# Shared expert of the last two chunks moved behind the last row tile

## What was changed

Chunks 6 and 7 lose their places at row tiles T2 + 24 and T2 + 27. TensorE does them behind the loop over the row tiles, and ScalarE does their gelu and copies behind its last store of results, interleaved with the last norms. VectorE's program is the same.

```diff
             result_at(c, n)
-        step_at("shared", (T2 + 24, 6), (T2 + 27, 7))
...
                 for c in JOINTS[n] if n in JOINTS else beside2["shared"][n]:
                     ups += [("hs", c * FC + f) for f in range(FC)]
                     downs.append(("sh", c))
+        for c in range(CHUNK0[NP] - 2, CHUNK0[NP]):
+            ups += [("hs", c * FC + f) for f in range(FC)]
+            downs.append(("sh", c))
...
             for n in range(NTOT - 1, NTOT + LAG):
                 for g in results_at(n):
                     store_pair(g)
-            for c in range(CHUNK0[NP] - 2, CHUNK0[NP]):
-                last_norm(c)
-                out_store(c)
+            c = CHUNK0[NP] - 2
+            shared_gelu(c)
+            shared_copy(c)
+            shared_gelu(c + 1)
+            last_norm(c)
+            shared_copy(c + 1)
+            out_store(c)
+            last_norm(c + 1)
+            out_store(c + 1)
...
                 for g in turned_at(n):
                     pair_transpose(g)
+            for c in range(CHUNK0[NP] - 2, CHUNK0[NP]):
+                shared_up(c)
+                shared_down(c)
```

## The computation

```python
logits = x_flat @ gate_w.T                      # 4096 rows, 8 experts
top_w, sel = jax.lax.top_k(softmax(logits), 2)  # two experts for each row
h = gelu(einsum('th,ehf->tef', x_flat, W1) + b1)
y = einsum('tef,efh->teh', h, W2) + b2
out = einsum('teh,te->th', y, combine)          # weighted by the row's two shares
sh = gelu(x_flat @ sW1 + sb1)                   # shared expert: every row
out = out + sh @ sW2 + sb2
x = x + layernorm(out)
```

## Baseline

| | before |
|---|---|
| median of 3 runs | 628.57 us (626.63 to 630.61) |
| the profiled execution | 631.2 us, its span 629.5 us |
| busy, share of the span | PE 76%, DVE 54%, ACT 39%, POOL 34% |
| chain of waits, by engine | PE 54%, DVE 30%, issue 6%, ACT 5%, POOL 2% |
| mean granted TensorE clock | 0.849 |

### Profiler output for the unedited kernel

The page is one execution under the profiler, slowest core; times in us unless marked ns, Lnnn a source line. Parts: engine busy times, 40 slices in busy tenths (PEclk is TensorE's granted clock), DMA queues, the critical chain, the costliest instruction groups (busy, mean ns, idle before and its releaser), DMA issues.

```text
span 629.5 us, 13017 instructions
## 1 busy us (share of the span) xinstructions
PE 480.2 (76%) x4432; PEld 402.4 (64%) x4432; DVE 338.7 (54%) x1358; ACT 244.9 (39%) x668; POOL 212.4 (34%) x235
## 2 busy tenths in 40 slices
PE   2589899885947856248789899789998999998600
PEld 2376677344937846225787698684798977997500
DVE  4973821326892993666656445656254730147434
ACT  1424431243211200331656366256554654655402
POOL 3000000007777775005037040374076500076071
PEclk9658999995977987557789999799998999997955
DMA  8590000060000001405434256262175842684211
GB/s 244 152 282 2 1 1 1 0 267 2 4 1 3 4 2 45 125 2 184 132 122 145 72 166 179 84 192 89 30 225 167 243 128 84 190 253 138 73 52 46
DMA packets 75777, 65.04 MB, mean 103 GB/s; under 512 B 10161, under 2 KB 60602, under 8 KB 75714
## 3 DMA queue, kind: packets, MB, share of 16 engines
q1 hardware_dynamic: 52290, 47.64, 25.6%
q0 software_dynamic: 6656, 8.44, 4.7%
q10 hardware_dynamic: 16768, 8.13, 4.4%
HBM read 41.63 MB, written 22.55 MB: 102 GB/s over the span
## 4 chain that ended last, share of the span: by engine, by line
PE 54%; DVE 30%; issue 6%; ACT 5%; POOL 2%; DMA 1%; SPq 1%; POOLq 0%; ACTq 0%; DVEq 0%
PE PS L1808 10%; PE PS L1819 9%; PE PS L1780 5%; DVE oht L1134 4%; PE PS L1791 4%; DVE onehot L1154 3%; PE PS L1692 2%; PE PS L1645 2%; PE PS L1515 2%; PE PS L1563 2%; POOL yg L631 2%; DVE sh L1342 2%; DVE st L1202 2%; PE PS L1695 2%; PE PS L1745 1%
## 5 line engine op out<-in xcount | busy, mean ns | idle before, releaser
L855 ACT ACTIVATE gT<-PS,biasT 128x128 f32<-128x128 f32 x368 | 103.6, 367 | 70.9 <-PE PS L1808 70.9
L603 POOL DMA_INDIRECT gathered<-scores,idx x80 | 81.2, 1015 | 116.0 <-DMA scores<-dstage 91.9
L1808 PE MATMUL PS<-xsT,w1t 128*128 128x128 f32 x736 | 106.5, 293 | 14.9 <-issue 8.2
L1808 PEld LDWEIGHTS PS<-xsT,w1t 128*128 128x128 f32 x736 | 97.1, 206 | 19.0 <-issue 18.8
L631 POOL DMA_INDIRECT yg<-result,pos_i x64 | 60.9, 952 | 126.0 <-DMA result<-yt 68.0
L1819 PE MATMUL PS<-w,gT 128*128 x736 | 100.3, 282 | 0.5 <-ACT gT L855 0.5
L619 POOL DMA_INDIRECT sorted<-X,pos_i x64 | 64.5, 1007 | 106.4 <-DVE pos_i L1305 87.3
L1819 PEld LDWEIGHTS PS<-w,gT 128*128 128x128 f32 x736 | 93.1, 199 | 1.0 <-issue 0.9
L1332 DVE COPY yt<-PS 128x256 f32<-128x256 f32 (+1 forms) x48 | 19.7, 412 | 80.2 <-PE PS L1819 77.1
L1692 PE MATMUL PS<-qkp,oht 128*128 128x32 bf16 x1152 | 37.2, 179 | 0.0
L1325 DVE COPY xsT<-PS 128x256 f32<-128x256 f32 (+1 forms) x48 | 19.4, 408 | 31.4 <-PE PS L1799 31.1
(11 more groups left out here) (276 smaller groups left out, 754.9 us busy)
## 6 DMA issues: line engine op xcount, KB each, us to landing
w1t<-in_L_ffn_W_dram SPq DMA_DIRECT2D x92, 256.0 KB, 3.0
xs<-sorted SPq DMA_DIRECT2D x44, 128.0 KB, 3.1
result<-yt ACTq DMA_DIRECT2D x44, 128.0 KB, 2.8
scores<-dstage SPq DMA_DIRECT2D x8, 512.0 KB, 2.6
sorted<-zeros SPq DMA_DIRECT2D x2, 1472.0 KB, 12.8
x<-in_L_attn_dense_dram SPq DMA_DIRECT2D x4, 512.0 KB, 6.8
w<-in_L_ffn_W_dram SPq DMA_DIRECT2D x8, 256.0 KB
out_dram<-fin ACTq DMA_DIRECT2D x8, 256.0 KB, 2.3
```

The lines of the kernel that those rows point to most:

```text
L603: pool.indirect_dma_start(gathered[:, j:j + 1], None, table, bass.IndirectOffsetOnAxis(ap=idx[:, j:j + 1], axis=0))\
L855: i = act.activation(gT[:, n % 3, f, :], PS[:, up_bank("tile", n), f * P:(f + 1) * P], ACT.Gelu, bias=biasT[:, f, n:n + 1])
L1808: m = pe.matmul(PS[:, up_bank("tile", n), f * P:(f + 1) * P], w1t[:, n % WS, f * P:(f + 1) * P], xsT[:, g % 2, n - PAIRS[g][0], :], start= ...
```

## On the chip

New time over old: 0.972, so faster.

The kernel is faster: 610.68 us median (609.01 to 613.47) against 629.17 us (626.63 to 630.61) for the kernel before, four runs of each. The ratio is 0.972, 95% interval 0.9685 to 0.9754, that is 15.5 to 19.8 us of 629.17.

The account below looks back on a forecast made before the run. The prediction took TensorE's gapless stream of row tiles as the bound; taking out chunks 6 and 7, 8.3 us each, gave 628.6 - 16.6 = 612 us. It predicted 612.5 us, 8 times in 10 between 609.5 and 618.

Parts of the forecast that it names:

- the term: In TensorE's stream ahead of the last row tile: removing chunks 6 and 7, 8.3 us each, saves 16.6 us.
- the chunks would be done before VectorE's sums want them: Behind the last row tile: chunks need 8.3 and 16.6 us plus about 1 us; sums start after 14.3 and 24.2 us.
- The margin of chunk 7: In the tail: chunk 7 done after 16.6 us plus about 1 us for ScalarE's copies, its sum at 24.2 us.
- a stream "without a gap", released by TensorE's progress alone: Over the row tiles: TensorE never waits, so later tiles, result stores and gathers all start 16.6 us earlier.
- the gathers of the third part's results come earlier and not get in the way: On GpSimd before the last 16 gathers: the previous gathers' results also come earlier, so they should not delay; no size given.
- milder loss: Behind the last row tile: TensorE idles, clock 0.50, chunks take 16.6 and 33.2 us, chunk 7 about 10 late: 622 us.
- other loss: Chunks only fill a wait for the last part's sorted rows or weights; moved at half clock they add 10 us: 638 us.

## Review

### Why the prediction came out right, and what it left out

**The main cause.** TensorE's row tiles up to the last one set when the last results are stored, when GpSimd can gather them, and so the end. The two chunks of the shared expert took 16.91 us of that stream, by the trace (25.30 us from row tile T2 + 24 to T2 + 28 with them, 8.39 us without), and behind the last row tile they take none: with their matmuls and gelus left out altogether the kernel took 611.06 us, with them behind the last row tile 610.68 us. Moved to another place that is still ahead of the last row tile, they gave only 1.7 to 3.8 us. The ratio of the timed runs puts the gain of the change at 15.5 to 19.8 us.

**The size.** The forecast took 16.6 us off, twice the 8.30 us of chunk 7, which made 612 us, and predicted 612.5 us; 610.68 us was measured. The removed time was 16.91 us from the tile ahead of chunk 6 to the tile behind chunk 7, so the term was right to 0.3 us.

**The tail.** The forecast said that the chunks would be done before VectorE's sums want them, 14.3 and 24.2 us after the end of its last copy of a result. Counted from that copy's start, as in the rest of this text, these are 14.57 and 24.54 us. In the changed kernel the matmuls of chunk 7 ended 16.8 us after that start (589.30 against 572.53), and the sums still waited for the gathers, at 14.56 and 24.54 us. The gathers set these times: 16 on GpSimd, most of them 1.25 us apart, and 2.45 us in the chain of waits until the last one has landed. The Trainium skill, "DMA: Bandwidth & Descriptors", section "Anatomy of one DMA — SWDGE (gpsimd) path", gives such a DMA a fixed cost of about 2.0 us and one microsecond more for each 436 kB; for a gather of 64 KB that makes an estimate of 2.15 us. The trace has 2.45 us, somewhat more, and it decides.

**The margin of chunk 7.** By the forecast's own numbers, 16.6 us and about 1 us for the copy against 24.2 us, it was 6.6 us; ScalarE's order was left out of that. In the trace ScalarE's copy of chunk 7 ends 23.15 us after the start of the last copy of a result and only 1.4 us ahead of the sum, but only because it stands behind the norm of chunk 6 in ScalarE's order: the matmuls had ended at 589.30 us, so a copy of 0.56 us right behind them would have left 597.07 - 589.30 - 0.56 = 7.2 us. That is the real room. With the down steps of both chunks done three times over, 7.15 us more for each chunk and 14.3 us in all, the second sum came 7.3 us later and found the copy as its releaser; 14.3 - 7.3 = 7.0 us had gone into the room.

**The step that failed: a stream "without a gap", released by TensorE's progress alone.** The forecast had TensorE go from row tile to row tile without waiting, and the gathers of the third part's results come earlier and not get in the way. In the last part the stream has gaps, and they come from VectorE, which waits for just these gathers. It sums the third part's gathered rows between two copies that TensorE needs. VectorE's timeline of the kernel before, and TensorE's just behind it:

```profile
562.36 2.31 DVE L1342 SCALAR_TENSOR_TENSOR sh<-yg,shares,sh 128x128 f32<-128x128 f32 x8 [2.88 <-DMA yg<-result,pos_i]
...
568.94 0.16 DVE L1352 SCALAR_TENSOR_TENSOR shiftf<-mvf,root 128x4 f32<-128x4 f32 x1
569.02 0.42 DVE L1325 COPY xsT<-PS 128x256 f32<-128x256 f32 x1
```

```profile
569.54 2.05 PE L1808 MATMUL PS<-xsT,w1t 128*128 128x128 f32 x8 [3.06 <-issue]
571.39 1.91 PE L1819 MATMUL PS<-w,gT 128*128 x8
573.09 1.92 PE L1808 MATMUL PS<-xsT,w1t 128*128 128x128 f32 x8
```

VectorE waited 2.88 us for gathered rows, summed them and took the root, and only at 569.02 copied the transposed rows. TensorE, put down as waiting for nothing that the profile shows, starts as soon as that copy is done. It then took 1.91 us for steps that take 1.06 us elsewhere: the clock had fallen. Windows of 10 us, before, and then in the kernel with only chunk 7 moved:

```profile
565.00:575.00 10.00, 6.95 (x39) 6.74 (x38) 8.38 (x38) 3.69 (x12) 7.56 (x9) 0.69 0.64 178
```

```profile
555.00:565.00 10.00, 8.68 (x76) 8.31 (x75) 7.68 (x34) 5.98 (x20) 7.56 (x9) 1.00 0.75 212
565.00:575.00 10.00, 7.97 (x69) 7.61 (x68) 8.29 (x38) 5.99 (x20) 2.32 (x3) 1.00 0.28 81
```

In the kernel before, the mean granted clock was 0.69 in this stretch. With one chunk moved it was 1.00, and TensorE's longest wait there 1.64 us instead of 3.06 us. In the changed kernel VectorE still waited 1.08 and 1.58 us for the third part's gathers; TensorE's longest wait was 2.55 us, and two steps behind it took 1.87 and 1.92 us. From the timelines of VectorE and TensorE in the changed kernel:

```profile
540.69 2.32 DVE L1350 SCALAR_TENSOR_TENSOR sh<-yg,shares,sh 128x128 f32<-128x128 f32 x8 [1.08 <-DMA yg<-result,pos_i]
...
551.61 2.32 DVE L1350 SCALAR_TENSOR_TENSOR sh<-yg,shares,sh 128x128 f32<-128x128 f32 x8 [1.58 <-DMA yg<-result,pos_i]
```

```profile
558.72 1.13 PE L1816 MATMUL PS<-xsT,w1t 128*128 128x128 f32 x8 [2.55 <-issue]
559.68 1.87 PE L1827 MATMUL PS<-w,gT 128*128 x8
561.35 1.92 PE L1816 MATMUL PS<-xsT,w1t 128*128 128x128 f32 x8
```

With both chunks moved into the last part but still ahead of its last row tile, VectorE waited for none of these gathers, the granted clock stayed at 1.00, and the stream was 3.96 us shorter with the same matmuls in it (80.85 against 84.81 us): that is about what the late gathers cost before. The forecast's sum had no term for these gaps. As they shrank, the stream became shorter by 1.1 us more than the chunks in the changed kernel's profile (18.0 us in all), and by about 2 us more with one chunk moved (10.6 us for one chunk of 8.4 us). Two more kernels have the stream of the change, the one without the two chunks and the one with their down steps repeated; there it was 2.0 and 1.8 us (57.47 and 57.75 us from row tile T2 + 28 to the last copy of a result, against 59.51 us before and 58.41 us in the changed kernel). So the gaps gave some 1 to 2 us, less than the spread of the changed kernel's runs (609.01 to 613.47 us), and the exact size is open, as each kernel has a single profile. That the forecast came close without a term for them was luck: nothing in it bounded them, and they happened to change by this little.

**The losses that were named.** The forecast's milder loss was that TensorE goes idle first and does the chunks at half clock, 622 us; it did not go idle, and the granted clock was 1.00 from 570 to 590 us. Its other loss, that the chunks only fill a wait for sorted rows or weights, 638 us, is refuted by the 8.39 us that TensorE took from row tile T2 + 24 to T2 + 28 without them.

### What to carry to other kernels

Find the last event that the tail hangs on (here the last result's store) and ask of every piece of work ahead of it on the same engine whether that event needs it; what only the very end needs can go behind it, up to the time in which the tail waits for something else. Work this room out from the trace for each piece, from the end of the work itself: a copy that stands behind something else in another engine's order can make it look smaller than it is. The Trainium skill, "Perfetto Trace Analysis", section "Optimization Strategy", advises to interleave regimes that are bound by different engines; the traces here agree, with TensorE busy for 0.00 of 10 us beside the last gathers before the change and for 9.30 of 10 us after it.

### What the runs showed of the hardware

A wait of TensorE can cost more than its length, since the clock may be lower behind it: behind the 3.06 us wait in the kernel before the next steps took 1.91 us instead of 1.06 us each, and behind the 2.55 us wait in the changed kernel two took 1.87 and 1.92 us, while behind waits of up to 1.64 us in the kernel with only chunk 7 moved the granted clock stayed at 1.00. The gathers were not slowed by TensorE and ScalarE working beside them: one every 1.25 us on GpSimd in the tail with TensorE idle (613.03, 614.28, 615.53 in the kernel before) and as well with TensorE on chunk 7's matmuls and ScalarE on its gelu (582.09, 583.33, 584.59 after).
